# Last expert layer: result plus x in slot order written to a second buffer, with three result buffers

**Trace summary.** One profiled execution on the slowest core, in us unless ns is written; L12 is line 12 of the kernel. 1 busy time (PEld: TensorE's weight loads), 2 busy tenths in 40 slices (PEclk: granted clock), 3 DMA queues, 4 the chain that ended last, 5 costly groups with the idle time before them and its releaser, 6 DMA issues.

```text
span 386.1 us, 9436 instructions
## 1 busy us (share of the span) xinstructions
PE 363.6 (94%) x2286; PEld 317.2 (82%) x2289; DVE 300.9 (78%) x615; ACT 243.0 (63%) x583; POOL 250.6 (65%) x949
## 2 busy tenths in 40 slices
PE   7799988999999999999999899999889998999984
PEld 3476655777999999999999899999657776999964
DVE  3789899776888888878999867777867777888853
ACT  4677656554555555566666555555764857999952
POOL 1459675620587778686989866866557641789860
PEclk9799999999999999999999999999989999999999
DMA  7906998667478787878999967571170065889805
GB/s 250 410 30 191 425 426 374 258 228 304 146 253 335 271 329 276 323 233 294 288 292 275 276 247 267 222 278 50 25 290 2 2 249 245 326 366 372 329 2 217
DMA packets 17765, 96.30 MB, mean 249 GB/s; under 512 B 5186, under 2 KB 5738, under 8 KB 12906
## 3 DMA queue, kind: packets, MB, share of 16 engines
q1 hardware_dynamic: 17738, 95.98, 66.8%
HBM read 62.36 MB, written 15.47 MB: 202 GB/s over the span
## 4 chain that ended last, share of the span: by engine, by line
PE 39%; DVE 16%; issue 11%; ACT 11%; DMA 9%; POOL 8%; POOLq 3%; SPq 1%; DVEq 1%; ACTq 0%
PE ps L1202 33%; DVE ps L906 8%; ACT hidden_hi L590 6%; POOL residual L533 6%; DMA expert_weights<-expert_weights_split 5%; DMA expert_weights_split<-expert_weights 3%; PE ps L1380 2%; ACT w_bot L654 2%; DVE ps L891 2%; DVE hidden_lo L910 2%; ACT gelu_out L585 1%; POOLq L525 1%; DMA b<-in_b_layer 1%; PE ps L1209 1%; POOL expert_weights L451 1%
## 5 line engine op out<-in xcount | busy, mean ns | idle before, releaser
L1202 PE MATMUL ps<-tile_x,expert_weights 128*128 128x384 f32 x672 | 138.1, 340 | 1.5 <-DMA expert_weights<-expert_weights_split 1.2
L1202 PEld LDWEIGHTS ps<-tile_x,expert_weights 128*128 128x128 f32 x672 | 115.2, 188 | 8.1 <-issue 1.5
L475 POOL TENSOR_TENSOR residual<-residual,tile_out 128x32 f32 x336 | 77.3, 268 | 41.1 <-DVE tile_out L916 41.1
L590 ACT CAST hidden_hi<-ps 128x384 fp32r<-128x384 f32 x112 | 53.9, 481 | 75.7 <-DVE ps L906 74.1
L910 DVE TENSOR_TENSOR hidden_lo<-ps,hidden_hi 128x384 fp32r<-128x384 f32 x112 | 62.5, 558 | 30.5 <-ACT hidden_hi L590 27.8
L465 POOL CAST tile_x<-x_hi_lo 128x64 fp32r x336 | 65.6, 246 | 21.5 <-issue 21.0
L1202 PE MATMUL ps<-hidden_hi,expert_weights 128*128 128x384 f32 x224 | 75.5, 337 | 1.0 <-DVE hidden_lo L910 1.0
L906 DVE TENSOR_TENSOR ps<-gelu_out,ps 128x384 f32<-128x384 f32 x112 | 62.1, 554 | 3.2 <-ACT gelu_out L585 2.9
L1202 PE MATMUL ps<-x_hi_lo,shared_weights 128*128 128x512 f32 (+1 forms) x192 | 55.6, 419 | 7.4 <-DVE hidden_lo L895 5.6
L585 ACT ACTIVATE gelu_out<-ps 128x384 f32<-128x384 f32 x112 | 55.7, 498 | 3.0 <-PE ps L1202 3.0
L1202 PEld LDWEIGHTS ps<-x_hi_lo,shared_weights 128*128 128x128 f32 x192 | 36.2, 194 | 21.3 <-DVE hidden_lo L895 10.3
(11 more groups left out here) (163 smaller groups left out, 536.1 us busy)
## 6 DMA issues: line engine op xcount, KB each, us to landing
expert_weights<-expert_weights_split SPq DMA_DIRECT2D x28, 1536.0 KB, 6.7
tile_weights<-w_hi_lo SPq DMA_DIRECT2D x23, 770.5 KB, 3.8
expert_weights_split<-expert_weights SPq DMA_DIRECT2D x8, 1536.0 KB, 10.6
weight_stage<-in_w_layer SPq DMA_DIRECT2D x8, 768.0 KB, 8.3
w_hi_lo<-in_w_layer SPq DMA_DIRECT2D x8, 384.0 KB, 7.0
x_raw<-in_x_feature SPq DMA_DIRECT2D x4, 512.0 KB, 6.3
x_slots<-in_x_feature SPq DMA_DIRECT2D x1, 2048.0 KB, 7.8
out<-out_rows SPq DMA_DIRECT2D x8, 256.0 KB, 2.7
```

Source lines behind the costliest of these rows:

```text
L475: last = pool.tensor_tensor(row, row, zs[:, par, q, :], ALU.add)
L590: act.copy(hh[:, c, 0:NT], bank(2 * c + 1, NT)).then_inc(f_hi, 1)
L1202: last = pe.matmul(out, w[a], m[b], start=start and n == 0, stop=stop and n == 2)
```

**Starting point.**

- median of 3 runs: 388.42 us (387.05 to 389.08)
- the profiled execution's own time: 387.85 us
- its span in the profile: 386.1 us
- mean granted TensorE clock: 0.987
- PE busy: 363.6 us (94%)
- DVE busy: 300.9 us (78%)
- ACT busy: 243.0 us (63%)
- POOL busy: 250.6 us (65%)
- POOL adds of the last layer (L533): 39.5 us, x168

**Reference program.**

```python
x = x + _L0_cond_ref(...)   # top-2 of 8 gated MLPs, and a shared one
x = x + _L1_cond_ref(...)   # linear layer with adapters
x = x + _L2_cond_ref(...)   # one weight matrix per batch
x = x + _L3_cond_ref(...)

def _L3_cond_ref(x, opcode_onehot, W_up, b_up, W_gate, b_gate, W_down, b_down):
    expert = jnp.argmax(opcode_onehot, axis=-1)
    ...
    hidden = jax.nn.silu(up) * gate            # up, gate: 128 -> 256 features
    out = jnp.einsum('bsh,bdh->bsd', hidden, wd) + bd[:, None, :]
    return out
```

**Patch.** The sum of a tile's result and `x_slots` is written to a row of a new buffer, `out_feature`, which lies in the memory of `residual`; before, the result was added in place to a row of `residual`. Empty slots get spare rows by slot number modulo 12, so neighbouring tiles use different ones for their first four slots, and the wait for the tile before stands ahead of the fifth add of a tile. The result buffers are three, VectorE takes the last three tiles and reads their 24 rows at once, and the table of empty slots takes one more small VectorE instruction. TensorE's dummy matmuls before the turn are 9 instead of 16, and the turn reads `out_feature`.

```diff
-        zs3 = at("tile_out3", RH + 18432, [P, 2, TB3, S])
+        zs3 = at("tile_out3", RH + 18432, [P, OUT3, TB3, S])
+        yout = at("out_feature", RC, [P, BP, S])
...
-            def add3(t, par):
+            def add3(t, buf):
...
                 pool.wait_ge(e_out, finished(t))
-
-                pool.wait_ge(e_add, t + CREDIT)
                 for q in range(TB3):
-                    row = res[:, bass.ds(rows[q], 1), :].rearrange("p a s -> p (a s)")
-                    last = pool.tensor_tensor(row, row, zs3[:, par, q, :], ALU.add)
+                    if q == FREE3:
+                        pool.wait_ge(e_add, t + OUT3)
+                    last = pool.tensor_tensor(yout[:, bass.ds(rows[q], 1), :].rearrange("p a s -> p (a s)"), zs3[:, buf, q, :],
+                                              x3s[:, bass.ds(TB3 * t + q, 1), :].rearrange("p a s -> p (a s)"), ALU.add)
                 last.then_inc(e_add, 1)
...
-            with pool.Fori(0, (T3 - 2) // 2) as i:
-                for par in range(2):
-                    add3(2 * i + par, par)
-            if T3 % 2:
-                add3(T3 - 3, 0)
+            with pool.Fori(0, (T3 - 3) // OUT3) as i:
+                for buf in range(OUT3):
+                    add3(OUT3 * i + buf, buf)
+            for t in range((T3 - 3) // OUT3 * OUT3, T3 - 3):
+                add3(t, t % OUT3)
...
-                late_step(dve.scalar_tensor_tensor(out=empty3.rearrange("p (t q) -> p t q", q=TB3),
-                                                   in0=found3.rearrange("p (t q) -> p t q", q=TB3), scalar=0.0,
-                                                   in1=kc[0:1, None, C_PAD:C_PAD + TB3].to_broadcast([1, T3, TB3]),
-                                                   op0=ALU.is_equal, op1=ALU.mult))
+                whole = SL3 // PADS * PADS
+                late_step(dve.scalar_tensor_tensor(out=empty3[:, 0:whole].rearrange("p (t q) -> p t q", q=PADS),
+                                                   in0=found3[:, 0:whole].rearrange("p (t q) -> p t q", q=PADS), scalar=0.0,
+                                                   in1=kc[0:1, None, C_PAD:C_PAD + PADS].to_broadcast([1, whole // PADS, PADS]),
+                                                   op0=ALU.is_equal, op1=ALU.mult))
+                late_step(dve.scalar_tensor_tensor(out=empty3[:, whole:], in0=found3[:, whole:], scalar=0.0,
+                                                   in1=kc[0:1, C_PAD:C_PAD + SL3 - whole], op0=ALU.is_equal, op1=ALU.mult))
...
-            for t in range(T3 - 2, T3):
-                _, rows = nc.values_load_multi_w_load_instructions(
-                    batch3[0:1, TB3 * t:TB3 * (t + 1)], engines=DVE, min_val=0, max_val=BP - 1,
-                    skip_runtime_bounds_check_because="the table holds batches and empty ones")
+            _, rows = nc.values_load_multi_w_load_instructions(
+                batch3[0:1, TB3 * (T3 - 3):], engines=DVE, min_val=0, max_val=BP - 1,
+                skip_runtime_bounds_check_because="the table holds batches and empty ones")
+
+            dve.wait_ge(e_add, T3 - 3 + OUT3)
+            for t in range(T3 - 3, T3):
                 dve.wait_ge(e_out, finished(t))
-
-                if t == T3 - 2:
-                    dve.wait_ge(e_add, T3 - 2 + CREDIT)
-                else:
-                    dve.wait_ge(last_add, 1)
                 for q in range(TB3):
-                    row = res[:, bass.ds(rows[q], 1), :].rearrange("p a s -> p (a s)")
-                    last = dve.tensor_tensor(row, row, zs3[:, t % 2, q, :], ALU.add)
+                    if q == FREE3 and t > T3 - 3:
+                        dve.wait_ge(last_add, t - T3 + 3)
+                    last = dve.tensor_tensor(yout[:, bass.ds(rows[TB3 * (t - T3 + 3) + q], 1), :].rearrange("p a s -> p (a s)"),
+                                             zs3[:, t % OUT3, q, :], x3s[:, TB3 * t + q, :], ALU.add)
                 last.then_inc(last_add, 1)
...
-            keep_busy(16, bank(7), kb[:, 0:P], kb[:, :])
-
-            pe.wait_ge(last_add, 2)
+            keep_busy(9, bank(7), kb[:, 0:P], kb[:, :])
+
+            pe.wait_ge(last_add, 3)
             for n in range(NG):
-                tokens = res[:, n * G:(n + 1) * G, :].rearrange("p b s -> p (b s)").rearrange("p (r w) -> p w r", w=4)
+                tokens = yout[:, n * G:(n + 1) * G, :].rearrange("p b s -> p (b s)").rearrange("p (r w) -> p w r", w=4)
```

More of the change, by code:

```diff
@@ L67 @@
 EARLY3 = 3
+OUT3 = 3
+PADS = 12
+FREE3 = PADS - TB3
 BUFS3 = 6
@@ L81 @@
 C_PAD = C_T + 40
-C_FULL = C_PAD + TB
+C_FULL = C_PAD + PADS
 C_Y = C_FULL + CEIL
@@ L117, in constants @@
     c[:, C_T:C_T + 40] = np.arange(40)
-    c[:, C_PAD:C_PAD + TB] = B + 1 + np.arange(TB)
+    c[:, C_PAD:C_PAD + PADS] = B + 1 + np.arange(PADS)
     c[:, C_FULL:C_FULL + CEIL] = TB * np.arange(CEIL) + 1
@@ L135, in sem @@
             return ctx.enter_context(nc.semaphore(name))
-        BP = B + TB
+        BP = B + PADS
         SIZE_ALL = 197440
@@ L435, in _ @@
             pool.sem_inc(m_add, CREDIT)
-            pool.sem_inc(e_add, CREDIT)
+            pool.sem_inc(e_add, OUT3)
             pool.memset(res[:, B:, :], 0.0).then_inc(cleared, 1)
@@ L696, in hi3, with result3 @@
                 act.copy(h3h[:, par, :, :], products3(par)).then_inc(e_hi, 1)
-            def result3(t, par, k):
+            def result3(t, j, par, k):
                 act.wait_ge(e_down, finished(t))
                 act.wait_ge(e_add, reusable(t))
-                act.activation(zs3[:, par, :, :].rearrange("p q s -> p (q s)"), bank(4 + par, NT3), ACT.Identity,
+                act.activation(zs3[:, j % OUT3, :, :].rearrange("p q s -> p (q s)"), bank(4 + par, NT3), ACT.Identity,
                                bias=bias3(k, 4)).then_inc(e_out, 1)
@@ L710, in tile3 @@
                 if result:
-                    result3(t - 2, j % 2, (j - 2) % BUFS3)
+                    result3(t - 2, j - 2, j % 2, (j - 2) % BUFS3)
                 hi3(t, j % 2)
@@ L726, in _ @@
             for t in range(T3 - 2, T3):
-                result3(t, t % 2, t % BUFS3)
+                result3(t, t, t % 2, t % BUFS3)
             for n in range(0, NG, 2):
```

**After the run.** The edit cost 1.8% of the run time.

| | before | changed |
|---|---|---|
| median, first measurement (7 runs each) | 388.42 us | 399.72 us |
| ratio of undisturbed runs, 95% interval | | 1.0179 (1.0124 to 1.0235) |
| median, on a second chip (13 and 4 runs) | 386.27 us | 395.47 us |
| ratio there, 95% interval | | 1.0263 (1.0206 to 1.0320) |
| last layer's first matmul to the turn, in the profile | 56.3 us | 66.1 us; second profile 66.2 us |

A forecast was written before the change was run, and what follows sets the result against it. The prediction took TensorE to bound the last layer's tiles, with ScalarE close behind, so that only the end gets shorter: 388.4 - 1.2 = 387.2 us, range 385.8 to 388.8 us.

The forecast's parts named there:

- The tiles are bound by TensorE, GpSimd keeps almost the same pace: Last layer's tiles: TensorE busy 5.00 of 5.00 us, GpSimd at 2.17 us a tile; the 23 tiles keep their pace.
- Eight adds of 242 ns are 1.94 us of a tile's 2.17 us: GpSimd in the last layer: eight adds of 242 ns take 1.94 us of each tile's 2.17 us.
- the rest is the wait between tiles: GpSimd between tiles: taking away the wait lets it catch up.
- TensorE doesn't run faster for it: Last layer's tiles: removing GpSimd's wait between tiles leaves TensorE's speed as it was; only the end gets shorter.
- I expect the second address to hide behind the add: GpSimd's adds: register work for a second address stays hidden behind each add of 242 ns.
- The prediction's own other side: GpSimd's adds grow to 290 ns by register work, a tile to 2.3 us, the kernel to about 391 us; slower 0.06.
- The end gets 1.2 us shorter: After the tiles: VectorE's adds end near 376.2 us instead of 377.39 us, 1.2 us gained.
- The gap of 0.67 us between VectorE's tiles: VectorE at the end: the 0.67 us lost between its two tiles goes.
- the load of 24 rows: VectorE at the end: 24 rows into registers, estimated at 1 us or a little more; adds begin near 372.9 us.

The follow-up runs named there:

- second profile: The changed kernel run once more, with nothing altered, for a profile beside the kernel before; 395.47 us, ratio 1.0263.

**Why the prediction was wrong.**

**The main cause.** The changed kernel is about 2% slower (7 to 10 us) because the second operand of GpSimd's adds is found by a register: `x_slots` at the tile's number. For it GpSimd's sequencer, which runs its register instructions and sends the adds to the engine, runs one more register instruction per add (32 ns) and a longer one (74 instead of 46 ns), and it sends an add each 205 ns instead of each 117 ns. The engine takes one each 210 ns. So the sequencer, which had been two to four adds ahead at the end of a tile, is one ahead or none, and the load of the next tile's batch rows into registers, 0.6 to 1.4 us in which it sends nothing, is no longer covered by waiting adds. With the slot of x fixed, so that most adds read the wrong x, and all the rest of the change in place the kernel took 385.4 us, against 395.5 us for the changed kernel and 386.3 us for the one before, on the same chip; with the loop written out, so that the slots are constants and everything is computed, it took 384.6 us beside 388.9 us before. With nothing of the change but this operand, the kernel before took 400.3 us.

**It is the sum that counts.** In the loop of the changed kernel a tile takes 1.65 us from its first add to the start of the next load (1.52 us, and in every third tile 1.9 to 2.2 us, where the loop turns), 0.98 us for the load, and 0.28 us from the load's end to the next tile's first add: 2.91 us, which is the mean distance of tiles there (17 distances). The same terms before were 1.00, 0.85 and 0.39 us, in all 2.24 us, little more than the 2.15 us that TensorE needs for a tile. So 0.65 us of the 0.68 us is the slower dispatch; the load is 0.13 us longer on the mean, for which no run shows a reason, and the third term 0.11 us shorter. Taking away either part is enough: without row loads between the adds, and with their 206 ns kept, the kernel took 383.9 us beside 388.9 us. One load of 24 rows for three tiles took away nothing (393.0 us), since it takes 2.9 us where one of 8 rows takes about 1 us.

**"The tiles are bound by TensorE, GpSimd keeps almost the same pace": right, and not used.** GpSimd took 2.17 us a tile, with no time to spare. On such an engine each thing that is added is paid, by 20 tiles: with 0.6 us more a tile the time from the last layer's first matmul to the turn grew by 9.9 us (66.2 instead of 56.3 us). From GpSimd's first tile to its last there are now 19 distances of 2.82 us, 53.6 us, where 20 of 2.20 us were 44.0 us: 9.6 us more, though one tile has gone to VectorE. The rest is 0.3 us more from the last GpSimd add to the turn, with three tiles on VectorE instead of two.

**"Eight adds of 242 ns are 1.94 us of a tile's 2.17 us", and the rest is the wait between tiles: here the sum broke.** It counted the engine's instructions and one semaphore wait. Even the 1.94 us came near by luck: the trace has 1.92 and 1.96 us for a tile's adds, but 242 ns is the shortest of the records, adds start 0.21 us apart, and in most tiles one of the eight takes 0.43 us or more. The sequencer's row load, median 0.8 us and up to 1.5 us, stood in no term of it: only the lead of the sequencer hid it. The idle time between tiles, 0.24 and 0.37 us in two of them, was put down to the wait for the tile before; where that wait was moved and the slots are constants, tiles are still 2.15 to 2.17 us apart. So that TensorE doesn't run faster for it came as forecast.

**"I expect the second address to hide behind the add": the step that failed.** The forecast put the second address at nothing, as long as an add stays at its length. The adds do stay 210 ns apart, but the address costs the sequencer 88 ns an add, 0.7 us in eight, and that was the lead under which the row load had been hidden: with it gone, tiles are 2.82 us apart instead of 2.20 us and GpSimd no longer keeps TensorE's pace. The prediction's own other side came near the cause, register work on a second address, and named 391 us; it looked for longer adds, 290 ns each, and not for a lead that is lost, and gave the slower side 6 in 100.

**"The end gets 1.2 us shorter": right in kind, half the size.** Where the tiles keep their pace, the time from the first matmul to the turn is 55.65 us, 0.66 us less than the 56.31 us before. The gap of 0.67 us between VectorE's tiles is gone, and 24 adds took 3.23 us, 3.3 forecast. Mis-sized was the load of 24 rows, put at 1 us or a little more; it takes 1.62 us, and the adds begin 52.4 us after the first matmul instead of the 51.8 us of the forecast (53.4 us before). In the changed kernel none of this shows, since VectorE waits 2.41 us for GpSimd.

**The load alone.** 8 rows take 562 to 577 ns at the end of the stage, where the weights have come. The Trainium skill, "DMA: Bandwidth & Descriptors", section "Latency and other measured facts", gives a floor of about 600 ns for such a `tensor_load`. The traces agree there. By that floor alone the changed kernel's tile would come to 1.52 + 0.6 + 0.28 = 2.4 us, an estimate; the last tiles of its loop are 2.36 us apart. The Trainium skill, "Perfetto Trace Analysis", section "GPSIMD Engine Instruction", advises to time GpSimd by the distance of starts and not by durations; here the record gives 253 ns for an add while adds start 210 ns apart.

**Left open.** Why a load of 8 rows takes 0.6 us at one time and 1.4 us at another while the weights stream in was not tested; only that all are near 0.57 us once they have come. The small table instruction and the dummy matmuls weren't tried apart. The kernel without row loads and the one with its loop written out had ratios to the kernel before of 0.988 and 0.990, which is more than the 0.66 us that the last layer's trace accounts for. Their earlier layers were 2.6 to 3.5 us shorter in the profile than those of the profile before, but so were the changed kernel's, by 2.4 us, which speaks against an effect of the last layer's code.

**What to carry to other kernels.**

When operands are addressed by registers, count the engine's sequencer as an engine of its own: per tile, the dispatches, the loads into registers and the time from load to first instruction, against the pace of the stage. In these kernels a load into registers was free only under a queue of instructions already sent, so what mattered is how far dispatch is faster than execution (117 against 210 ns hid a load of 0.85 us, 205 against 210 ns hid next to nothing). Where an index is known when the kernel is built, write the loop out, or keep the operand at an address that is already in a register.

**What the runs showed of the hardware that I had not expected.**

- A second address from registers cost GpSimd's sequencer 88 ns an add (205 instead of 117 ns), by one more instruction of 32 ns and one of 74 instead of 46 ns.
- A load into registers grows with its values: on VectorE 8 rows took 0.61 us and 24 rows 1.62 us, with no weights streaming, and 8 rows on GpSimd 0.57 us. While they stream, 24 rows took 1.8 to 3.6 us on GpSimd, 8 rows 0.6 to 1.8 us.
- A row can name a cause that isn't one. The changed kernel's GpSimd adds at 347.03 us are put down to ScalarE's result that ended at 346.89 us, but that was a later tile's result; their own had been there for 6.2 us. ScalarE had waited for GpSimd to free one of the three buffers. What the adds waited for was the row load, which ended at 346.75 us: from each load's end to the first add it is 0.28 us, in all tiles of the loop.
